# The bias product of the routed experts in bf16 on 128 rows, in place of fp32 on 32 rows

### What does this kernel compute?

```python
for _ in range(ITERS):                       # 2
    ctx = jnp.concatenate([integrated, v], axis=-1)
    ...
    ctrl = _experts(ctx_e, flat_idx, expert_w1, expert_b1, expert_w2, expert_b2)
    x_r, v_r = _inl(ctrl, x_e, v_e, mu)
    ...
# _experts:
h = _gelu(ctx @ w1[e] + b1[e])
o = h @ w2[e] + b2[e]
out = out + jnp.where((idx == e)[:, None], o, jnp.float32(0))
```

### What does the change do?

The table is no longer kept in fp32 in the weights but in `bias3`, a bf16 tile of 128 rows: rows 0 to 31 hold the table rounded to bf16, rows 32 to 63 what that left, rounded to bf16, rows 64 to 95 what was left then, rows 96 to 127 zero. One product of `bias3` with `ohb` sums the three parts. Vector instructions make the parts on the chip in stage D1 of the first stream, from three copies that land in the tile `steps`. The order tables MERGE and BANK_OF are new as a whole.

```diff
@@ slot_bias @@
-                for r, (c, bk) in enumerate(zip(gates(n), bks)):
+                for c, bk in zip(gates(n), bks):
                     at = (t - 1) * 384 + "abg".index(c) * 128
-                    rows = slice(32 * r, 32 * r + 32)
-                    nc.tensor.matmul(seqs(bk[:]), part("dyn", "ex_b2")[rows, at:at + 128], oht(s, rows),
-                                     start=True, stop=False)
+                    nc.tensor.matmul(bk[:], bias3[:, at:at + 128], ohb[:], start=True, stop=False)
@@ tiles @@
+        bias3 = sb("bias3", [128, W_DYN["ex_b2"]], BF16)
+        def slot_bias_f32():
+
+            return steps.rearrange("p s n -> p (s n)")[:, 0:W_DYN["ex_b2"]]
@@ VectorE, new @@
+            def bias_parts():
+
+                dve.wait_ge(landed["dyn"], 16 * 5)
+                bias = slot_bias_f32()
+                V.memset(bias3[96:128, :], 0.0)
+                step(V.tensor_copy(bias3[0:96, :], bias[0:96, :]))
+                step(V.tensor_tensor(bias[0:96, :], bias[0:96, :], bias3[0:96, :], ALU.subtract))
+                for r in (1, 2):
+                    last = V.tensor_copy(bias3[32 * r:32 * r + 32, :], bias[32 * r:32 * r + 32, :])
+                step(last)
+                step(V.tensor_tensor(bias[64:96, :], bias[64:96, :], bias3[64:96, :], ALU.subtract))
+                step(V.tensor_copy(bias3[64:96, :], bias[64:96, :]))
@@ VectorE, stage_d1 @@
+                if k == 0:
+                    bias_parts()
+                    yield
@@ loads @@
             for r in range(3):
-                act.dma_start(part("dyn", "ex_b2")[32 * r:32 * r + 32, :],
+                act.dma_start(slot_bias_f32()[32 * r:32 * r + 32, :],
                               packs["dyn"][0:32, bias_at:bias_end]).then_inc(landed["dyn"], 16)
@@ MERGE["PE"], first two rows; all of MERGE and BANK_OF is replaced likewise @@
-        "0000111000002000000000000122300000000000000030030211111111111111111131111111111011000001100112100002"
-        "0220222222222222202200002222212200000222002020202203233333311111333113333333000013131313313313333333"
+        "0000111100000200000000000022300000000000000000230311111111111111111131111111010000011110011110200020"
+        "2102222222200000022201222200022222020200220220222331111133333333301133333300033113311133123333333"
```

More of the change, by code:

```diff
@@ L103 @@
     PE=(
-        "0000111000002000000000000122300000000000000030030211111111111111111131111111111011000001100112100002"
-        "0220222222222222202200002222212200000222002020202203233333311111333113333333000013131313313313333333"
[L106 to L112, removed]
+        "0000111100000200000000000022300000000000000000230311111111111111111131111111010000011110011110200020"
+        "2102222222222200000022201222200022222020200220220222331111133333333301133333300033113311133123333333"
+        "3330101111331111110011110010000002222200002200001022220212113212222212222120122212121111111100001100"
+        "1111202202000000011002333332330303003000301330000000000003002233330003003330333223322230030000111101"
+        "0000000002022201101011001111101012222222313132211111130011111111111111301111113202222211111111121111"
+        "1112333233330211121222221121213333233323000222222333300222322222222222000202222211000112222222232222"
+        "2333322210200232323232332333332331111313111333333122233333333333333233311331322222233113133333333313"
+        "3332222033331331131111131111111111111111111121211211111111313121132211113111111111103331312111313113"
+        "1131311113111102233232121221222222223223322222222222222223222222222222222233222333333333333333333333"
         "33333333333333333333333333333"
@@ L115 @@
     DVE=(
[L116 to L120, removed]
@@ L121 @@
-        "2202000020002222022202200331130212222203322222220023333233333333332332233203322223322300111331111111"
-        "3333333331111333333322113211313333211122222213333333330113332323231233232113131213313133100122112211"
-        "213312321212123331132333333333113132322332232022332323232232223033133033132332303132333333"
+        "0000000010011110100120112222100020102313333130020003200000222321311111100111031100300310000103012002"
+        "2200000001010200001022022222222000311113333211110133210003332113331100000033111111111111110012222022"
@@ new lines @@
+        "2220323031221221111112222022222202112012212100000000000000000010012002200333322223333303110210233233"
+        "0000000000333300333333030000300000233231111110001000000000021111111111001011000110001101002231133311"
+        "1111111111223331111213111112222222003301121111212112222222112113311221112212221111113322003222222222"
+        "2020200020022200202220220033113120222223032220022333333333333333303322202233202223322322211131113111"
+        "1133333333333311132233321313333311122111331333333320112232323231232321313232113113121333132231221100"
@@ L124 @@
+        "1233123121212123333133313332333113132322332232022332323232203022203313331331323323323333333"
     ),
     ACT=(
[L126 to L133, removed]
+        "0010000000021000000000000000030121111111111111111110101310000001020120122222222200000000002010022200"
+        "2022200220020222331333333303311113031133113132333330330011111111311111111111100100000020002222220022"
@@ new lines @@
+        "0012111321222222222222222202212112111111001100010210000000000001122232333303033003000301000000000322"
+        "3333303300330000333303333332230020000110001110100222000111110011100111100022222311223111111001111111"
+        "1133031111111122211222111111121112333322220322111211222211111333233320002222223032332222222222220222"
+        "2100112222222222323321022233332233333333333322222011113333333322233333331333333113333222223313333333"
+        "3133333331213311133311111111112121111133213111111103313312131111131233221221222322222222232222222232"
@@ L134 @@
+        "03333333333313333333332333333"
     ),
     POOL=(
-        "0001100001222331111300002222033330000000011101100000000000002211221121111100001111111133331111312200"
-        "0220222202111122222222222220000000000000000222033233333331111331333333333332221111121111111111112333"
-        "3022222222222222222333331003333333333333333321111110000223222233010133330101222201233333"
-    ),
-    SP=(
[L141 to L144, removed]
+        "0001101000221121331322000022030303300000001111001000000000002222111112111100001111111111113133232222"
@@ new lines @@
+        "2232020001111222220222222220000000000000000111133022233233133333333333333331111111111111111122222333"
+        "3222220222222222222333331003333333333333333321111110000223222233000033331110122221233333"
+    ),
+    SP=(
+        "0000000000000000000000000000000000010001101111011111111111111111111111111112112122222221221222222222"
+        "2222222222222223223232333333323333333333333333333333333333300000000000030000000000011111111111111111"
+        "1111112222222222222222222222233333333333333333333333111111111111111111111111111111111111111111111111"
+        "1111111112121122222212222222222212222222222222222322323233333332333333333333333333333333333333"
@@ L147 @@
 BANK_OF = (
[L148 to L157, removed]
+    "0000111100231203141432566734636746764766446734637347363745757675756756534253624472747374273742556556"
+    "1001653013236157405473034343744473737347347074530761453201743746676717317163505350324017526407135644"
+    "3146361631313136316413654716305070101077670607156432065435463464543434354654645356534062175340363241"
+    "6776457657633637503123600603036026574557457571546203754167070536746350126734150672341230636464631316"
+    "4032761540361574205051630131065137213311561563163630563653127512512125136241362431043101427416527475"
+    "6765467301627564275563542460137031704730571330530175017545417530241530570414520174365017462347234773"
+    "3424747473247610546303514620736631513641035747741671211105150153270130572633263232637520134725642342"
+    "4234324645757525273546102507346153706745163610220645132176171212762162726261763162761161263261676570"
+    "7162106271326254607604345022414137365253752561563375030707537605705673506070057705650670360607607030"
+    "367303636736767637"
 )
@@ L387, in build @@
         B2 = range(PER_CHUNK)
-        w = {name: sb(f"w_{name}", [128, sum(parts.values())]) for name, parts in PACKS.items()
+        w = {name: sb(f"w_{name}", [128, sum(parts.values()) - parts.get("ex_b2", 0)]) for name, parts in PACKS.items()
              if name not in ("stage", "ffn0", "ffn1", "ffn3")}
@@ L401, in part @@
                     return w[pack][:, at:at + width]
-                at += width
+                if n != "ex_b2":
+                    at += width
             raise KeyError(name)
@@ L2154, in _ @@
             act.dma_start(w["dyn"][:, 0:bias_at], packs["dyn"][:, 0:bias_at]).then_inc(landed["dyn"], 16)
-            act.dma_start(w["dyn"][:, bias_end:], packs["dyn"][:, bias_end:]).then_inc(landed["dyn"], 16)
```

(3 more changed lines are left out.)

### What does the profiler show before the change?

The page is one execution under the profiler, slowest core; times in us unless marked ns, Lnnn a source line. Parts: engine busy times, 40 slices in busy tenths (PEclk is TensorE's granted clock), DMA queues, the critical chain, the costliest instruction groups (busy, mean ns, idle before and its releaser), DMA issues.

```text
span 1144.4 us, 18768 instructions
## 1 busy us (share of the span) xinstructions
PE 899.9 (79%) x5875; PEld 630.0 (55%) x5875; DVE 722.0 (63%) x2334; ACT 586.7 (51%) x1131; POOL 405.4 (35%) x443
## 2 busy tenths in 40 slices
PE   0177578887757878989889899999799999896681
PEld 0176557675645655444454555445545488685570
DVE  7684355364463675756866864988787786754451
ACT  0023254765445547885647857656464666532240
POOL 1433554356356453424430501118002502226323
PEclk9997789997876989998999999999899999978786
DMA  9256555554403213200012100000000276556671
GB/s 328 75 152 181 145 178 169 155 160 122 126 19 111 62 58 100 54 14 21 6 42 79 45 8 27 13 1 1 1 1 1 94 209 196 159 161 179 183 211 57
DMA packets 129809, 111.76 MB, mean 98 GB/s; under 512 B 11144, under 2 KB 125456, under 8 KB 129392
## 3 DMA queue, kind: packets, MB, share of 16 engines
q1 hardware_dynamic: 119936, 90.49, 27.2%
q0 software_dynamic: 6144, 12.60, 3.8%
q10 hardware_dynamic: 3632, 7.48, 1.9%
HBM read 91.85 MB, written 21.70 MB: 99 GB/s over the span
## 4 chain that ended last, share of the span: by engine, by line
PE 52%; DVE 14%; ACT 8%; issue 7%; POOL 6%; another core or an unknown queue 5%; DMA 5%; SPq 2%; POOLq 0%; DVEq 0%; ACTq 0%
PE bank L705 11%; PE bank L1031 8%; PE bank L641 5%; PE bank L753 5%; PE bank L1054 5%; PE bank L648 2%; DMA x_group<-x_slots 2%; POOL x_slots L2654 2%; DMA att<-in_stage 2%; ACT L2167 2%; PE bank L722 2%; ACT att L2260 1%; PE bank L999 1%; PE bank L792 1%
## 5 line engine op out<-in xcount | busy, mean ns | idle before, releaser
L705 PE MATMUL bank<-xt_group,w_gu 128*128 128x128 f32 (+1 forms) x1356 | 201.4, 298 | 44.7 <-ACT hid L2205 23.6
L705 PEld LDWEIGHTS bank<-xt_group,w_gu 128*128 128x128 f32 (+1 forms) x1356 | 182.0, 205 | 59.5 <-ACT hid L2205 24.2
L2167 ACT ACT_TABLE_LOAD x122 | 156.5, 1283 | 12.4 <-DVE negmax L1599 4.2
L1031 PE MATMUL bank<-picked,w_dyn 128*128 128x512 f32 x320 | 147.8, 612 | 0.0
L753 PE MATMUL bank<-w_dn,hid 128*128 128x128 f32 (+1 forms) x678 | 106.5, 292 | 16.4 <-DVE hid L1556 7.4
L2613 POOL TENSOR_SCALAR rstd<-mv 128x4 f32<-128x4 f32 x32 | 6.7, 208 | 282.5 <-DVE mv L1360 281.8
L753 PEld LDWEIGHTS bank<-w_dn,hid 128*128 128x128 f32 (+1 forms) x678 | 92.9, 204 | 24.8 <-DVE hid L1556 9.4
L1031 PEld LDWEIGHTS bank<-picked,w_dyn 128*128 128x128 f32 x320 | 60.2, 195 | 74.1 <-issue 72.8
L1556 DVE TENSOR_TENSOR hid<-bank,hid 128x256 f32<-128x256 f32 (+1 forms) x80 | 35.7, 454 | 91.8 <-ACT hid L2207 67.7
L2739 POOL TENSOR_TENSOR att<-att,lsm 128x512 f32<-128x512 f32 x64 | 67.8, 1078 | 56.9 <-DVE lsm L1790 50.6
L2672 POOL DMA_INDIRECT nx<-y_slots,pos x48 | 47.1, 980 | 115.2 <-DMA y_slots<-early 104.2
(11 more groups left out here) (343 smaller groups left out, 1846.3 us busy)
## 6 DMA issues: line engine op xcount, KB each, us to landing
w_gu<-in_ffn SPq DMA_DIRECT2D x53, 342.0 KB
w_gu<-in_ffn SPq DMA_DIRECT2D x60, 256.0 KB
x_group<-x_slots SPq DMA_DIRECT2D x57, 192.0 KB
y_slots<-early SPq DMA_DIRECT2D x57, 192.0 KB
w_dn<-in_ffn SPq DMA_DIRECT2D x53, 192.0 KB
w_dn<-in_ffn SPq DMA_DIRECT2D x60, 128.0 KB
w_gu<-in_ffn SPq DMA_DIRECT2D x60, 128.0 KB
w_dn<-in_ffn SPq DMA_DIRECT2D x60, 64.0 KB
```

The source lines that it names most:

```text
L705: last = nc.tensor.matmul(bk[0:rows, o:o + 128], w_gate_up(k, st, j, half, f), xt_group[:, group_slot(k, st, g), c:c + 128], start=True, s ...
L1031: last = nc.tensor.matmul(bk[:], part("dyn", "ex_w2")[:, h * 384 + at:h * 384 + at + 128], picked[:, 2 * h + t - 1, :], start=False, stop= ...
L2167: A.preload_act_table_set(name)
```

### How long did it take before?

| | us |
|---|---|
| median of 3 runs | 1150.36 |
| lowest, highest | 1141.98, 1151.8 |
| the profiled execution | 1146.2 |
| its span in the trace | 1144.4 |

### What did the forecast say?

The prediction took PE to bound the kernel in stage F: about 7 us freed by the product, less at most 2 us for the split, leaves about 5 us. It expected 1146 us, and 1131 to 1161 in 8 cases of 10.

### What happened to the run time?

Change in run time: +0.32%.

| | before | after |
|---|---|---|
| median of 42 runs, us | 1146.96 | 1149.99 |
| lowest, highest | 1136.51, 1155.54 | 1144.88, 1157.9 |
| the profiled execution, us | 1146.2 | 1150.63 |
| its span in the trace | 1144.4 | 1148.8 |

The ratio is 1.0032, with a 95% interval of [1.0017, 1.0047]: the change made the kernel slower by 0.3%, some 3.7 us of 1146.96.

A forecast was written before the change was run, and what follows sets the result against it.

The forecast's parts named there:

- Products on different groups of 32 rows run beside each other, so the old ones hold PE for 17 us and not for the sum of their records.: Stage F, old bias products: four or six records each hold PE 1.06 us; 16 such groups make 17.0 us.
- The new ones take 10.0 us, so 7 us of PE come free.: Stage F, bf16 products on 128 rows: 0.25 us each, no overlap, together 10.0 us, freeing about 7 us of PE.
- In stage F PE is the limit, so what is freed comes off nearly whole.: Stage F, 700 to 800 us: PE busy 95.8 of 100 us, so time saved on bias products comes off nearly whole.
- The split takes some 4 us of DVE and at most 2 us of it reach PE.: Splitting the table on DVE: some 4 us where DVE is busy half the time; at worst 2 us reach PE.
- The new order can win or lose some 10 us.: Earlier stages, where PE idles 8 of 50 us: a new order of engines can win or lose some 10 us.
- The strongest way to slower: the new order makes PE wait in the routed stages, and eats more than the product brings.: Routed stages: PE waits on DVE or a transfer, over 1 us in some 15 places, ending at 1163 us.

### Why the prediction of slightly faster was wrong

The main cause: the new order tables of the engines, which came with the change, cost more than the bf16 product brings. With the whole change in the old order and its split in an idle stretch of DVE the kernel measured 0.9979 [0.9947, 1.0012] of before; with the new tables it measured 1.0032 [1.0017, 1.0047]. The difference, 0.5% or 6 us (0.2 to 0.9% by both intervals), is the price of the tables for the changed kernel. With the bf16 product and the split cut to two memsets and one cast it is about 0.7% (0.5% by the medians): 1.0050 [1.0021, 1.0078] with the new tables, 0.9977 [0.9947, 1.0007] with the old. On the kernel before, with neither product nor split changed, the same tables cost 1.1%: 1167.86 us against 1152.74, ratio 1.0109 [1.0073, 1.0145]. The old tables alone are not enough, though: with the split right ahead of maxima whose scores were waiting, the whole change in the old order measured 1.0033 [1.0004, 1.0061], as slow as the changed kernel. Why the new tables are slower, down to one wait, isn't shown.

The prediction added up 7 us won by the product, at most 2 us lost by the split and nothing for the order. By the ratios, product and well-placed split together won 2.4 us in the old order, and the new tables lost 6 us: 3.7 us slower. That the time lies within 1131 to 1161 us is no support for the mechanism, as that range covers either sign. The forecast of 1146 us also started from a median of three runs, 1150.36 us; over 42 runs the kernel before takes 1146.96 us, so that the same sum would have given 1142 us.

Point by point:

- *Products on different groups of 32 rows run beside each other, so the old ones hold PE for 17 us and not for the sum of their records.* Right in the groups read: 1.06 us each, whether of two or three gates; 16 of them make 17 us. The Trainium skill, TensorE: Matmul & The Clock Gate, Part 3, says the same of small products that start on different row groups, with 3.07 times the speed for four of them; the trace agrees in kind, three fp32 products taking as long as two.
- *The new ones take 10.0 us, so 7 us of PE come free.* Right, a little low: 0.44 us for two and 0.64 us for three make 8.6 us, so some 8.3 us come free.
- *In stage F PE is the limit, so what is freed comes off nearly whole.* Too high for the old order. With the product alone (the split cut to two memsets and one cast) the kernel measured 0.9977 [0.9947, 1.0007], 0.2 us less by medians and 2.7 us by the ratio. The lower end, 6.1 us, is still short of 8.3. The traces give two places for the rest. Between its first and last bias product PE does nothing for 35.4 and 34.1 us in the two traces of the old order with fp32 products, and for 36.3, 39.4 and 41.0 us in the three with bf16 ones; the last two lack 17 and 15 of some 2330 matmul records and so read somewhat high. So 1 to 5 of the 8 us turned into waits for other engines. And behind the last bias product these three take 239.7 to 242.1 us to the end, the two others 234.4 and 235.3. PE's granted clock between these products was 0.98 in the kernel before and 0.96 to 0.97 in the three, but 0.96 in the other trace with fp32 products too; what it took there isn't settled. In the new order the product and the split together measure more: 1.0032 against 1.0109, about 0.8% or 9 us (0.4 to 1.2% by both intervals). The new tables suit the changed kernel better than the kernel before, but they are still slower for it than the old ones.
- *The split takes some 4 us of DVE and at most 2 us of it reach PE.* Right for the changed kernel, a little low in size: it took 4.7 us, with 4.92 us of idle time behind it, and with the split cut the kernel was no faster (1.0050 [1.0021, 1.0078] of before). The prediction left out a memset of 0.38 us, and took 0.8 us for a subtraction that took 0.95. It is right only because of the place. The same instructions right ahead of the maxima of a softmax, whose scores waited some 2.8 us for them, cost about 4 us (split alone: 1156.67 us against 1152.74, ratio 1.0035 [0.9999, 1.0072]); moved 12 us later into a wait of 5.70 us, they cost nothing that shows.
- *The new order can win or lose some 10 us.* The step that failed. The size was about right, but in the sum the order stood at nothing: I carried it in the range alone, without a reason for zero, and took the whole of product less split, 5 us, as the likeliest gain. The order lost 6 us, and the kernel came out 3.7 us slower. In the traces the new order reaches stage F 13.3 us later than the old one with the same product, with 10.6 us less work of PE between 100 and 460 us, and wins 9.9 us of it back later.
- *The strongest way to slower: the new order makes PE wait in the routed stages, and eats more than the product brings.* The outcome is this one, a third as large as priced (1163 us was given: 12.6 us slower, 3.7 were measured). The mechanism is another: no 15 small waits on DVE or a transfer, but a later start of stage F, with waits for ACT of up to 9.1 us ahead of it, and one of 4.53 us for ACT at its end.

### What carries over to other kernels?

When a change brings a new static schedule (a fixed order of work for every engine), it is two changes: a local one that the profile prices, and a schedule whose effect, 0.5 to 1.1% here, is as large as a small local gain or larger, and for which the old trace gave no price. Time the old schedule with the new instruction first. Put one-off vector work behind an instruction that the trace shows waiting on another engine (DVE's own bracket of idle time gives the length of the hole), never ahead of a reduce whose input is ready. And look at row groups before making a small product cheaper: three fp32 products side by side on 32 rows each cost as much as two, so bf16 saved 0.42 us of three and 0.62 us of two.

### What did the runs show of the hardware?

- The same split ran slower beside GpSimd, in the one run where they met. Its cast of 96x768 took 0.56 us in the changed kernel and 1.18 us in the run with the split in the hole, its subtraction 0.95 and 1.68 us. In that run GpSimd worked on tensor operations of 128x512 through the cast and the first part of the subtraction:

```profile
207.10 4.35 POOL L2655 TENSOR_TENSOR att<-att,rowsum 128x512 f32<-128x512 f32 x4 [6.42 <-DVE rowsum L1625]
```

  The four took 4.35 us there, and 4.03 us ten us earlier with no split beside them. In the changed kernel GpSimd had only indirect DMA issues at that time. The Trainium skill, GPSIMD Engine Reference, Specifications, has GpSimd share its SBUF interfaces with VectorE, with contention for instructions with two SBUF inputs or in a two-port mode; the trace agrees for the subtraction, which has two such inputs and took 1.8 times as long; the cast, with one input, took 2.1 times as long, and the trace doesn't show its mode.
- The row count of a product does not set its price: in the kernel before, a record of an fp32 product of 512 columns took 0.59 us at the least with 32 rows and also with 128. A bf16 product of 128 rows and 512 columns holds PE for 0.21 to 0.25 us, and its weight load takes 0.10 us against 0.18 us for an fp32 one of 32 rows.
- The same wait of PE was followed by a lower clock in one execution and not in another. With the whole change in the old order, the split ahead of the maxima, four records of 512 columns behind a wait of 0.75 us took 3.52 us, with a granted clock of 0.56 from 749.5 to 753 us. With the split in the hole the same four took 2.05 us behind the same wait, at a granted clock of 1.00. In the 49 us ahead of the wait PE had been busy for 46.9 and 47.1 us, at a granted clock of 1.00 in both; what lets the clock fall in one of them isn't shown.
